# Two transformer layers on eight cores: the wait for layer 1's v moved from the third unit to the first weighted sums

### What is the reference?

```python
q = (q_in @ Wq + bq).reshape(Bsz, Sq, N_HEADS, dk).transpose(0, 2, 1, 3)
k = (k_in @ Wk + bk).reshape(Bsz, Sk, N_HEADS, dk).transpose(0, 2, 1, 3)
v = (v_in @ Wv + bv).reshape(Bsz, Sk, N_HEADS, dk).transpose(0, 2, 1, 3)
scores = jnp.einsum('bhqd,bhkd->bhqk', q, k) / math.sqrt(dk)
scores = jnp.where(mask == 0, jnp.float32(-1000000000.0), scores)
attn = jax.nn.softmax(scores, axis=-1)
ctx = jnp.einsum('bhqk,bhkd->bhqd', attn, v)
```

### What does the change do?

In layer 1's list the step v_aug stands after unit 3 and no longer after unit 1; only VectorE acts on it. TensorE's wait for v (v_ready) is taken out of unit 2 and put in front of the weighted sums. These matmuls, the work of VectorE and the data are otherwise the same.

```diff
     run = units(1, b)
     if b == 0:
-        run[2:2] = [("v_aug", ALL, 1)]
+        run[4:4] = [("v_aug", ALL, 1)]
...
                     if a == 2:
                         pe.wait_ge(own_memory, HG)
-                if u == 2:
-                    pe.wait_ge(v_ready, vs)
                 if u < unit_count(a):
...
                     q = m0 // GROUP + g
+                    pe.wait_ge(v_ready, vs)
                     pe.wait_ge(pt_act, 2 * (q + 1))
```

### What does the profiler show before the change?

How to read it: one execution, slowest core, us unless ns; L and a number is a source line. 1 busy time by engine, 2 the same in 40 slices (tenths; PEclk the granted TensorE clock), 3 DMA queues, 4 the chain that set the end, 5 groups by cost and what they waited for, 6 DMA issues and landing times.

```text
span 181.6 us, 4503 instructions; the slowest of 8 cores (173.5 to 181.6 us)
## 1 busy us (share of the span) xinstructions
PE 152.7 (84%) x1690; PEld 119.1 (66%) x1690; DVE 104.7 (58%) x443; ACT 95.7 (53%) x252; POOL 18.0 (10%) x41
## 2 busy tenths in 40 slices
PE   0797997697789999994779999999999966886594
PEld 0474666585779899993535765765665845875493
DVE  1373455136432536473545678779678776896851
ACT  2433456254357335512555868969867923467620
POOL 6300001010030000001000000000001001025430
PEclk9999999799799999998766999999999995799969
DMA  5899999200000000000000000000000000000000
GB/s 114 214 316 323 297 305 356 92 4 2 4 0 0 4 0 0 0 2 4 0 0 0 0 4 0 0 7 0 4 0 0 4 0 2 0 4 0 16 4 14
DMA packets 4021, 9.50 MB, mean 52 GB/s; under 512 B 528, under 2 KB 2464, under 8 KB 3872
## 3 DMA queue, kind: packets, MB, share of 16 engines
q1 hardware_dynamic: 3712, 9.01, 16.0%
q10 hardware_dynamic: 288, 0.20, 0.4%
HBM read 9.08 MB, written 0.13 MB: 51 GB/s over the span
## 4 chain that ended last, share of the span: by engine, by line
PE 67%; DVE 13%; ACT 9%; issue 7%; DMA 2%; DVEq 0%; ACTq 0%
PE bank L1065 8%; PE bank L957 8%; PE bank L1049 7%; PE bank L969 7%; PE bank L879 5%; PE bank L985 4%; ACT soft L636 4%; PE bank L903 3%; PE bank L889 3%; PE bank L1105 3%; DMA xs<-x_in 2%; PE bank L1122 2%; PE bank L764 2%; DVE soft L1342 2%; PE bank L1080 2%
## 5 line engine op out<-in xcount | busy, mean ns | idle before, releaser
L636 ACT ACTIVATE soft<-soft,nmax 128x256 f32<-128x256 f32 x64 | 28.2, 498 | 9.2 <-DVE nmax L1342 9.2
L1342 DVE CUSTOM_DVE_ANT_0 soft<-bank,mbias 128x256 f32<-128x256 f32 x64 | 24.1, 420 | 8.7 <-PE bank L957 8.7
L957 PE MATMUL bank<-k_own,q_s 64*128 64x256 f32 x128 | 23.3, 448 | 2.4 <-DVE v_aug L1263 2.4
L969 PE MATMUL bank<-idt,soft 128*128 128x128 f32 x128 | 21.7, 297 | 0.0
L969 PEld LDWEIGHTS bank<-idt,soft 128*128 128x128 f32 x128 | 14.5, 148 | 9.4 <-ACT soft L636 5.4
L604 ACT ACTIVATE soft<-hid,nmax 128x160 f32<-128x160 f32 (+7 forms) x32 | 10.7, 403 | 18.6 <-DVE nmax L1311 16.5
L1311 DVE CUSTOM_DVE_ANT_0 hid<-bank,shift_bias 128x160 f32<-128x160 f32 (+7 forms) x32 | 8.0, 305 | 16.2 <-PE bank L889 16.2
L1477 DVE SCALAR_TENSOR_TENSOR bs<-bank,comb,bs 128x128 f32<-128x128 f32 x30 | 9.1, 346 | 12.3 <-PE bank L1065 12.1
L957 PEld LDWEIGHTS bank<-k_own,q_s 64*128 64x128 f32 x128 | 10.9, 196 | 8.0 <-issue 3.7
L1049 PE MATMUL bank<-xT,w_s 128*128 128x256 f32 (+1 forms) x64 | 13.6, 357 | 0.1
L1349 DVE COPY pT<-bank 128x512 f32<-128x512 f32 x16 | 11.0, 687 | 4.1 <-PE bank L969 4.1
(11 more groups left out here) (174 smaller groups left out, 271.5 us busy)
## 6 DMA issues: line engine op xcount, KB each, us to landing
w_s<-w_in SPq DMA_DIRECT2D x8, 512.0 KB, 11.3
wm_s<-wm_in SPq DMA_DIRECT2D x1, 1728.0 KB, 19.2
row<-rows_in SPq DMA_DIRECT2D x1, 640.0 KB, 10.1
wf_s<-wf_in SPq DMA_DIRECT2D x1, 512.0 KB, 16.9
wa_s<-wa_in SPq DMA_DIRECT2D x1, 384.0 KB, 15.5
mbias<-mask_s_in SPq DMA_DIRECT2D x1, 256.0 KB, 14.3
mbias<-mask_c_in SPq DMA_DIRECT2D x1, 256.0 KB, 16.2
wa_s<-wa_in SPq DMA_DIRECT2D x1, 192.0 KB, 5.8
```

What stands on the lines that cost most here:

```text
L636: t.done(act.activation(p_s[:, m % 3, lo:hi], sc_s[:, m % 3, lo:hi], ACT.Exp, bias=nmax[:, m % HEADS, j:j + 1], scale=-1.0), exped)
L957: pe.matmul(bank_[:, 0:SEQ], q_s[mine, a - 1, P * b:P * (b + 1)], k_own[mine, a - 1, u, :], start=True, stop=True).then_inc(qk, 1)
L969: ins = pe.transpose(bank_[:, to:to + P], p_s[:, e % 3, lo:lo + P], idt[:, :])
L1342: t.done(v.tensor_tensor_reduce(sc_s[:, m % 3, lo:hi], SCORE_BANKS[m % 2][j][:, 0:SEQ], add, -SCALE, BIG, ALU.add, ALU.min, nmax[:, m % HE ...
```

### How long did it take before?

| | us |
|---|---|
| median of 3 runs | 182.18 (181.3 to 184.05) |
| the profiled execution: time | 183.38 |
| the profiled execution: span of its slowest core (core 3) | 181.6 |
| spans of the 8 cores | 173.5 to 181.6 |
| granted TensorE clock, mean of a core | 0.924 to 0.971 |
| PE busy on core 3 | 152.7 (84%) |
| DVE busy | 104.7 (58%) |
| ACT busy | 95.7 (53%) |

### Did it help?

Run time went down by 1.3%.

The changed kernel takes 180.06 us (median of 4 runs, 180.0 to 180.42), the kernel before beside it 182.44 us (181.3 to 184.05). The ratio is 0.9874, with a 95% interval of 0.9842 to 0.9906: some 2.3 us, or 1.3%, faster. The ratios leave out executions in a second, slower state that both kernels show at times, so they can differ a little from those of the medians. The profiled execution took 180.42 us, with spans of 172.2 to 178.6 us on the cores.

What follows compares the result with a forecast made beforehand. TensorE was taken as the bound, with only layer 1's entry loose. 182.2 - 1.6 us for the sooner start gave 180.6, and an expected 0.6 us for the clock gave 180.0 us, range 177.4 to 182.3.

Steps and rivals of the forecast that it cites:

- the two terms: At layer 1's entry: first transposes about 1.6 us sooner, giving 180.6; the clock, an expected 0.6 us more, giving 180.0.
- the chance of the clock: Behind layer 1's entry gap: two chances in ten that the slowest core keeps much of 2.9 us, expected 0.6 us.
- the sooner start: Layer 1's first transposes come about 1.6 us sooner (91.65 against 93.3), and most of it should reach the end.
- The v step: VectorE's v step, 0.48 us, moves into unit 3's turn, where VectorE waits for TensorE anyway; weighted sums will not wait.
- The way to a slower kernel: Clock falls anyway, v step delays unit 4's scores 0.5 us, one more 2.9 us slow stretch later: about 184 us.

### Why the time came out as predicted, with the two terms the wrong way round

The forecast was 180.0 us and the kernel took 180.06. The direction, the size and the place were right, but the sum was put together from two terms of which neither had the right size, and a third was left out. That the total agrees to 0.06 us is in part luck.

**The main cause is TensorE's clock.** Before the change TensorE stood idle for 2.42 us in front of layer 1's unit 2 (a unit is a step that makes the scores of two heads and the transposes of the step two before it), and on all eight cores its granted clock then fell from about 1.00 to 0.50. It stayed there for some 3.5 us on two cores and 6.9 on six; a unit takes 2.20 us at that level against 1.22 at the upper one. After the change the idle time is 0.18 and 0.99 us with the scores of unit 2 between, and the clock stays up on all eight cores. The clock alone was measured by filling the old gap with nine matmuls that nobody needs, while the wait and all real work kept their order: from layer 1's first scores to its first weighted sums the kernel took 10.9 to 11.2 us in place of 12.4 to 13.8, and as a whole 0.9898 of the time before (0.9829 to 0.9967), some 1.9 us less, where the change itself gives 0.9874 (0.9842 to 0.9906), 2.3 us. The intervals overlap widely, so the clock's share is read from the traces, one execution of each kernel: from layer 1's first scores to the end the mean of the cores is 92.4 us before, 89.9 to 90.0 with the gap filled and 89.4 after the change, so the clock alone gives 2.4 to 2.5 of 3.0 us. The mean span of the eight cores over all executions that the ratio uses fell by 2.36 us with the gap filled, from 178.67 to 176.31, and by 2.32 us with only the wait moved and the v step left in place, from 177.65 to 175.33. Each of these is uncertain by some 0.3 us (the scatter between executions), so what the order adds to the clock does not show in them. The reverse agrees as to the fall: with the wait moved but unit 2's scores held back until the last key copy, so that TensorE is idle for 2.03 us at a stretch, the clock fell on all eight cores again and the ratio was 0.9994 (0.9951 to 1.0036), although the scores came 0.4 us sooner than before. The mean span was 177.35 us, against 177.65 of the kernel before beside it. The one execution of it with a trace, the fastest of twelve, lost less: 90.8 us from the first scores to the end.

**The step that failed: the chance of the clock.** The prediction saw that the slow units cost 2.9 us and named the shorter gap as what might save them, but gave this two chances in ten and 0.6 us. In the profiled execution the fall was avoided on every core, which is worth 12.4 - 10.9 = 1.5 us on two cores and about 2.9 on six. The forecast's own rows said more than was made of them: a clock of 0.95 from 90 to 92 us, in the gap, and 0.50 from 94 to 96, on the core that was read, made the idle time the likely cause of the fall.

**The step that was too large: the sooner start.** The prediction put 1.6 us on unit 2's transposes, the first of layer 1, because it compared their start, 93.3, after scores at the slow level, with 91.7. Of this 0.6 us was the slow clock again, counted as order. At the upper level the moved wait is worth 10.9 - 9.9 = 1.0 us up to the first weighted sums: that is the difference between the kernel before with its gap filled and the changed kernel. What ends the idle time in front of the transposes was named rightly: VectorE's last key copy, which frees the transposes' bank. That idle time was expected at some 1.3 us and measured 0.99.

**What was left out: a part is given back.** The stretch up to the first weighted sums is 2.5 us (two cores) to 3.8 us (most) shorter. From there to the end the changed kernel takes 79.5 to 79.7 us on seven cores, the kernel before 78.5 on two and 79.1 to 79.2 on six. On the two cores with 78.5 the mean clock there was 0.96, where after it is 0.94: a longer time at the lower level later on. On the other six the clock is the same, and 0.3 to 0.6 us are lost all the same. Most of this is a price of the wait in its new place. It stood in front of unit 2 of each of layer 1's four runs of units, and now stands in front of each of the eight groups of weighted sums. The first two groups are 2.91 to 2.92 us apart before the change and 3.07 to 3.08 after it, on all eight cores, and the first is 43.85 us ahead of the last before and 44.15 after (one core of each). With only the place of the wait different, in front of unit 2's transposes or of the weighted sums, and the v step in its old place in both, it is 43.85 against 44.12 us. So 0.3 us go with the new place of the wait, whatever the v step does; a wait for a semaphore that has long been raised was not free here. In what way it costs the time is not shown, and what is left, up to 0.3 us, stays open. On the mean of the cores 3.0 us remain: 2.5 for the clock and 1.0 for the order, less 0.5.

**What of 3.0 us is seen.** The metric is the slowest core. In both profiled executions that is the one with the longest work ahead of layer 1's first scores, whose length differs by 6 to 7 us between cores in both kernels, with the clock there. The medians differ by 182.44 - 180.06 = 2.4 us. So the total of the forecast owes something to terms that offset each other: 0.6 us too much for the order, 0.9 to 2.3 us too little for the clock, and nothing for what is given back.

**The v step.** The forecast said that moving VectorE's v step costs nothing, as it hides. It costs and gives nothing that can be seen: with the step left in its old place and only the wait moved the kernel took 179.95 us against 180.06, with a mean of 89.4 us from layer 1's first scores to the end in both.

**The way to a slower kernel** that the forecast named was a fall of the clock all the same, with a later v step in unit 4's way and one more slow stretch later, at 184 us. No core of the profiled execution showed the fall at this place. On the two cores that had lost least before, the time at the lower level later on did grow, as said above.

### What carries over to other kernels?

Read a wait of TensorE together with the granted clock of the stretch behind it: a wait of 2.42 us cost 1.5 to 2.9 us more in the units that followed, more than the 1.0 us that the sooner start gave. Put a wait at the first instruction that needs the data, and let work that is ready run inside an idle stretch, since a shorter and broken stretch can matter more than the time at which that work is done. Put it there once, though: in front of each of eight groups the wait took back 0.3 us. A wait only in front of the first group would be the next thing to try; no run did. To split such a gain, fill the gap with matmuls that nobody needs and change nothing else: what that gives is the clock, and what is left is the order, with whatever the moved work or waits cost elsewhere.

### What did the runs show of the hardware?

In one profiled execution of each kernel the outcome was graded by the idle time and not all or nothing: the clock fell on all eight cores behind 2.42 and 2.03 us of unbroken idle time, on two of eight behind 0.18 and 1.30 us with scores between, and on none behind 0.18 and 0.99 us. Both the length and the break changed between 2.03 us and 0.18 with 1.30, so which of the two saved the six cores was not told apart. A fall behind the gap lasted some 3.5 us on two cores of the kernel before (a mean clock of 0.86 over 12.37 us is 2 x 0.14 x 12.37 at the lower level) and some 6.9 on the others (0.75 over 13.82 us). The Trainium skill (TensorE: Matmul & The Clock Gate, "HAM oscillation — how this bites in real kernels") describes the same pattern with waits for DMA, where each burst behind a wait starts at the lower level; here the wait is one for VectorE, and the trace agrees, with 0.95 in the gap and 0.50 from 94 to 96 us, behind it.

The matmuls of the identity that were put into the old gap show as two passes of 128 columns each. They took 3.39 us for the 28 passes of 14 matmuls and 2.27 us for the 18 of nine, that is 0.12 to 0.13 us a pass at the upper level, where I had reckoned with 2.2 us for 28 passes, or 0.08.

The wait for v, long raised, in front of each group of weighted sums went with 3.07 to 3.08 us between the first two groups on every core whose trace shows both, in the three kernels that have it; the kernels without it had 2.91 to 2.92.
